# Cross-attention in fp32: one late store split into 125 and 3 lines, and ScalarE's last loop turn written out

## The chip, the core and the metric
The kernel runs on one core of a Trainium2 chip. The metric is the device time of the launch in microseconds (us); the median of three runs before the change is 360.42 us (360.3 to 360.69).

## What is computed
64 batches; in each, 512 rows of x attend to 77 rows of a context, width 512, all in float32:

```python
scores  = jnp.einsum('brd,bfd->brf', H_real, H_fake)   # H_real = x, (64, 512, 512)
weights = jax.nn.softmax(scores, axis=-1)              # H_fake = ctx_1024, (64, 77, 512)
context = jnp.einsum('brf,bfd->brd', weights, H_fake)
return H_real + context
```

## The kernel before
The host lays x and the context out transposed and side by side, so that one batch is one DMA of 128 lines (partitions) of 9472 bytes into `xc_sb`, and its output `out_sb` is 128 lines of 8192 bytes. There are eight buffers of each (UNROLL = 8); batch b uses slot b % 8.

Every engine runs the same sequence of steps t = 0 to 63, each for its own part, and semaphores order them. In step t TensorE turns the context of batch t-1 (line 277), multiplies the scores of batch t (267), turns the probabilities of batch t-1 (287) and multiplies the output of batch t-2 into four PSUM banks (300). ScalarE takes the exponentials (358) and copies turned tiles out of PSUM (323). VectorE (DVE) finds the maximum (416) and adds x to the four chunks of batch t-2 (391), and each add raises `chunk_added`. GpSimd (POOL) normalises and arranges the context.

SyncE issues the loads (159): the load of batch b goes out when all four chunks of batch b-8 are added, since it takes the same slot. The stores of batches 0 to 61 are issued by ScalarE at the end of its step b+2 (348), behind the two copies of `high_ctx`, one DMA of 1 MB each. The last two batches, 62 and 63, are stored by SyncE in four chunks each (172), 128 lines of 2048 bytes per chunk, as the adds come. At its end SyncE waits for each slot's semaphore `stored[s]` (196) to reach 16 times the number of its DMAs; a DMA raises it by 16 in all.

`steps` (helper) writes a number of steps out ahead of the loop (PEEL = 7), then runs a loop of 8 steps per turn (ROUNDS = 7), and writes out the rest. For ScalarE that is steps 0 to 6, a loop over steps 7 to 62, and step 63. `Batch(i, offset)` has the plain step number in `offset` only where a step is written out; within the loop it is 7 to 14, and `index` is computed from the loop's register.

The profile names DMA queues: q1 carries what SyncE issues, q10 what ScalarE issues, q8 and q14 fetch instructions. 16 DMA engines serve them all.

Of the kernel before, what the change touches and what calls it, by code (L numbers as in the profile page):

```python
# [41 lines left out]
P = 128  # L42
UNROLL = 8
Q = 32
H = 64
DMA = 16
# [2 lines left out]
TILES = 4  # L49
CHUNKS = 4  # L50
LINE = 64


class Batch:
# [10 lines left out]

def cross_attention(nc, xcT, outT):
    B, _, W = xcT.shape
    K, T, C = KEYS, TILES, CHUNKS
    R = T * P
# [6 lines left out]
    ROUNDS = (B - 1) // UNROLL  # L76
    assert PEEL >= 3 and ROUNDS >= 3

    with ExitStack() as stack:  # L79
        def sbuf(name, shape, dtype=F32):  # L80
            return stack.enter_context(nc.sbuf_tensor(name, shape, dtype))
# [4 lines left out]
        def semaphore(name):  # L86
            return stack.enter_context(nc.semaphore(name))
# [6 lines left out]
        out_sb = [sbuf(f"out_sb{s}", [P, C * R]) for s in range(UNROLL)]  # L94
# [21 lines left out]
        stored = [semaphore(f"stored{s}") for s in range(UNROLL)]  # L116
# [20 lines left out]
        context_ready = semaphore("context_ready")  # L137
        chunk_added = semaphore("chunk_added")

        def tiles(bank):  # L140
            return bank[:, 0:T * K].rearrange("p (t k) -> p t k", t=T)

        def steps(engine, step, end, peel=PEEL, rounds=ROUNDS):

            for t in range(peel):
                step(0, t)
            with engine.Fori(0, rounds) as i:
                for u in range(UNROLL):
                    step(i, peel + u)
            for t in range(peel + rounds * UNROLL, end):  # L150
                step(0, t)
# [3 lines left out]
        @block.sync  # L155
        def _(sp):
            def load(b):
                if b.offset > 0:
                    sp.dma_start(xc_sb[b.slot][:], xcT[b.index]).then_inc(x_loaded[b.slot], DMA)
                    return  # L160

                sp.dma_start(xc_sb[0][:, T * R:W], xcT[0, :, T * R:W]).then_inc(first_ctx_loaded, DMA)
                for t in range(T):
                    rows = slice(t * R, t * R + R)
                    sp.dma_start(xc_sb[0][:, rows], xcT[0, :, rows]).then_inc(first_loaded[t] if t else x_loaded[0], DMA)

            def store_by_chunk(b):

                for c in range(C):
                    sp.wait_ge(chunk_added, b.index * C + c + 1)  # L170
                    part = slice(c * R, c * R + R)
                    sp.dma_start(outT[b.index, :, part], out_sb[b.slot][:, part]).then_inc(stored[b.slot], DMA)

            def reload(i, t):
                b = Batch(i, t)

                sp.wait_ge(chunk_added, (b.index - UNROLL) * C + C)
                load(b)

            for t in range(UNROLL):  # L180
                load(Batch(0, t))

            rounds = B // UNROLL - 1
            with sp.Fori(0, rounds) as i:
                for u in range(UNROLL):
                    reload(i, UNROLL + u)
            for t in range(UNROLL + rounds * UNROLL, B):
                reload(0, t)

            for t in range(B - 2, B):  # L190
                store_by_chunk(Batch(0, t))

            for s in range(UNROLL):
                by_chunk = s in ((B - 2) % UNROLL, (B - 1) % UNROLL)
                stores = len(range(s, B, UNROLL)) + (C - 1 if by_chunk else 0)
                sp.wait_ge(stored[s], stores * DMA)

        @block.gpsimd
# [46 lines left out]
        def _(pe):  # L245
# [9 lines left out]
            def score(b):  # L255
                if b.offset == 0:
                    pe.wait_ge(first_ctx_loaded, DMA)
                pe.wait_ge(x_loaded[b.slot], b.round * DMA + DMA)
                if b.offset >= 2:

                    pe.wait_ge(exps_ready, b.index - 1)
                for t in range(T):
                    if b.offset == 0 and t > 0:
                        pe.wait_ge(first_loaded[t], DMA)
                    for c in range(C):
                        for h in (slice(0, H), slice(H, P)):
                            last = nc.tensor.matmul(tiles(scores[b.parity])[h, t, :], x_sb[b.slot][:, t, c, h],  # L267
                                                    ctxT_sb[b.slot][:, c, :], start=(c == 0), stop=(c == C - 1))
                last.then_inc(scores_ready, 1)
# [49 lines left out]
        @block.scalar  # L319
        def _(act):  # L320
            def copy(out, in_):

                return nc.scalar.activation(out, in_, ACT.Copy)  # L323

            def high_ctx(b):
                stack0, stack1 = ctx[b.parity]
                act.wait_ge(ctx_turned, b.index + 1)
                if b.offset >= 2:

                    act.wait_ge(context_ready, b.index * C - C)  # L330
                copy(stack0[:], ctx_ps[:])
                copy(stack1[3 * Q:P, :], ctx_ps[0:Q, :]).then_inc(ctx_high_ready, 1)

            def high_probs(b):
                stack0, stack1 = pT[b.parity]
                act.wait_ge(probs_turned, b.index + 1)
                copy(stack1[0:3 * Q, :], pT_ps[0:3 * Q, :])

            def complete_probs(b):
                stack0, stack1 = pT[b.parity]  # L340

                copy(stack1[3 * Q:P, :], pT_ps[0:Q, :])
                copy(stack0[2 * Q:P, :], pT_ps[2 * Q:P, :]).then_inc(probs_high_ready, 1)

            def store(b):

                act.wait_ge(chunk_added, b.index * C + C)
                act.dma_start(outT[b.index], out_sb[b.slot][:]).then_inc(stored[b.slot], DMA)

            def exponentiate(b):  # L350

                act.wait_ge(neg_max_ready, b.index + 1)
                if b.offset >= 2:

                    act.wait_ge(probs_ready, b.index - 1)
                s = b.parity
                for r in range(T):
                    last = nc.scalar.activation(exps[s][:, r, :], tiles(scores[s])[:, r, :], ACT.Exp,  # L358
                                                bias=neg_max[s][:, r:r + 1], accum_out=row_sum[s][:, r:r + 1])
                last.then_inc(exps_ready, 1)  # L360

            def step(i, t):
                if t >= 1:
                    high_probs(Batch(i, t - 1))
                exponentiate(Batch(i, t))
                if t >= 1:
                    complete_probs(Batch(i, t - 1))
                high_ctx(Batch(i, t))
                if t >= 2:
                    store(Batch(i, t - 2))  # L370

            steps(act, step, end=B)
            high_probs(Batch(0, B - 1))
            complete_probs(Batch(0, B - 1))

        @block.vector
        def _(dve):
# [33 lines left out]
            def find_max(b):  # L411
                dve.wait_ge(scores_ready, b.index + 1)
                if b.offset >= 2:

                    dve.wait_ge(exps_ready, b.index - 1)
                nc.vector.tensor_reduce(neg_max[b.parity][:], tiles(scores[b.parity]), AX.X, ALU.max,  # L416
                                        negate=True).then_inc(neg_max_ready, 1)
# [63 lines left out]
```

## Time and profile before

| | us |
|---|---|
| median of the runs | 360.42 |
| the profiled execution | 360.58 |
| its span, first to last instruction | 358.7 |
| TensorE busy (matmul) | 340.2 |
| VectorE busy | 277.4 |
| ScalarE busy | 268.1 |
| GpSimd busy | 116.9 |
| HBM read and written | 77.59 MB and 67.11 MB |

The page cuts the span into 40 slices of 9 us. TensorE's and the DMA engines' rows are both nearly full, so neither row alone says which one sets the time; the starts of the steps, the waits and short stretches near the end do. The granted clock of TensorE is full (2.4 GHz) in all but the last slice. A DMA share is a mean over 16 engines: one engine at work is 0.06. Where a stretch begins and ends within packets, the share can pass 1 a little.

### The profile page before, as it was taken

Reading aid. Unit: us, or ns where it says so; the run is one execution under the profiler, and the core shown is the slowest. Engines: PE = TensorE matmul, PEld = TensorE weight load, DVE = VectorE, ACT = ScalarE, POOL = GpSimd, SP = SyncE. Lnnn points to the kernel's source line nnn. Section 1 sums busy time; section 2 is a strip of 40 time slices with the busy share of each in tenths; the row PEclk is TensorE's granted clock in tenths of the full one; section 3 lists DMA queues with packets and bytes.
Section 4 is the critical chain, followed back from the end, with each engine's and each line's share of the span. In section 5 each row is a group of like instructions: output and inputs, shape, how many; then the busy total and the mean of one; then the engine's idle time right before and its main releaser. Section 6 shows DMA issues by size and latency. Waiting matters only on the chain.

```text
span 358.7 us, 13808 instructions
## 1 busy us (share of the span) xinstructions
PE 340.2 (95%) x5132; PEld 294.3 (82%) x5132; DVE 277.4 (77%) x519; ACT 268.1 (75%) x833; POOL 116.9 (33%) x262
## 2 busy tenths in 40 slices
PE   8899999999999999999999999999999999999972
PEld 6788888888888888888888888887888878878851
DVE  1387888878888888888888888778777787787883
ACT  1787787778778877877787788777687787776860
POOL 1432443344234324433442343242332433423310
PEclk9999999999999999999999999999999999999998
DMA  7999999999999999999999999999999999998466
GB/s 249 430 412 426 422 427 422 423 424 425 429 427 425 427 426 425 426 432 426 427 425 425 428 429 426 425 426 428 426 429 425 427 427 424 428 430 348 164 274 214
DMA packets 19888, 144.93 MB, mean 404 GB/s; under 512 B 2208, under 2 KB 2336, under 8 KB 3872
## 3 DMA queue, kind: packets, MB, share of 16 engines
q1 hardware_dynamic: 10944, 79.70, 53.4%
q10 hardware_dynamic: 8928, 65.02, 43.1%
q8 instruction: 10, 0.16, 0.2%
q14 instruction: 6, 0.05, 0.0%
HBM read 77.59 MB, written 67.11 MB: 403 GB/s over the span
## 4 chain that ended last, share of the span: by engine, by line
PE 60%; DMA 30%; DVE 3%; ACT 3%; issue 2%; POOL 0%; DVEq 0%; ACTq 0%; SPq 0%; POOLq 0%
DMA xc_sb<-xcT 30%; PE scores L267 27%; PE context L300 19%; PE pT_ps L287 7%; PE ctx_ps L277 5%; DVE out_sb L391 2%; ACT exps L358 2%; PE context L249 2%; ACT pT L323 1%; DVE pT L396 0%; POOL probs L224 0%; DVE ctx L396 0%; DVEq L79 0%; ACTq L79 0%; DVE inv_sum L424 0%
## 5 line engine op out<-in xcount | busy, mean ns | idle before, releaser
L323 ACT ACTIVATE pT<-pT_ps 96x512 fp32r<-96x512 f32 (+2 forms) x192 | 113.5, 591 | 69.5 <-PE pT_ps L287 67.2
L391 DVE TENSOR_TENSOR out_sb<-context,xc_sb 128x512 f32<-128x512 f32 x256 | 164.3, 684 | 0.5
L267 PE MATMUL scores<-xc_sb 128*64 128x77 f32 x4096 | 152.6, 231 | 6.5 <-DMA xc_sb<-xcT 6.5
L267 PEld LDWEIGHTS scores<-xc_sb 128*64 128x64 f32 x4096 | 142.6, 136 | 19.3 <-DMA xc_sb<-xcT 11.9
L224 POOL TENSOR_TENSOR probs<-exps,inv_sum 128x308 f32<-128x308 f32 (+1 forms) x128 | 73.6, 598 | 226.3 <-DVE inv_sum L424 144.5
L300 PE MATMUL context<-pT,ctx 128*128 128x512 f32 x512 | 134.2, 404 | 0.8 <-issue 0.8
L300 PEld LDWEIGHTS context<-pT,ctx 128*128 128x128 f32 x512 | 91.4, 189 | 17.9 <-issue 1.2
L358 ACT ACTIVATE exps<-scores,neg_max 128x77 f32<-128x77 f32 x256 | 78.3, 317 | 8.1 <-DVE neg_max L416 8.1
L416 DVE TENSOR_REDUCE neg_max<-scores 128x4 f32<-128x308 f32 x64 | 30.6, 479 | 64.8 <-PE scores L267 64.8
L323 ACT ACTIVATE ctx<-ctx_ps 128x512 fp32r<-128x512 f32 (+1 forms) x128 | 75.7, 591 | 2.3
L358 ACT ACTIVATION_READ_ACCUMULATOR exps<-scores,neg_max 128x1 f32 x256 | 51.1, 200 | 0.0
L396 DVE TENSOR_TENSOR pT<-pT_ps,pT 77x512 fp32r<-77x512 f32 x64 | 43.3, 677 | 1.1 <-ACT pT L323 1.0
L287 PE MATMUL pT_ps<-identity,probs 128*128 128x128 f32 x256 | 41.9, 286 | 2.2 <-DVE pT L396 2.1
L396 DVE TENSOR_TENSOR ctx<-ctx_ps,ctx 77x512 fp32r<-77x512 f32 x64 | 43.3, 677 | 0.7 <-ACT ctx L323 0.6
L277 PEld LDWEIGHTS ctx_ps<-identity,ctx_cols 128*128 128x128 f32 x256 | 31.7, 140 | 9.2 <-POOL ctx_cols L210 0.8
L277 PE MATMUL ctx_ps<-identity,ctx_cols 128*128 128x128 f32 x256 | 38.6, 273 | 0.5 <-DVE ctx L396 0.5
L287 PEld LDWEIGHTS pT_ps<-identity,probs 128*128 128x128 f32 x256 | 26.7, 140 | 8.0 <-POOL probs L224 2.7
L209 POOL COPY ctx_cols<-xc_sb 128x308 f32<-128x308 f32 x64 | 28.6, 448 | 1.6 <-DMA xc_sb<-xcT 1.6
L210 POOL COPY ctx_cols<-xc_sb 128x180 f32<-128x180 f32 x64 | 21.9, 342 | 0.0
L424 DVE RECIPROCAL inv_sum<-row_sum 128x4 f32<-128x4 f32 x64 | 11.4, 178 | 7.2 <-ACT exps L358 2.9
L249 PE MATMUL context<-ones 128*128 128x512 f32 x12 | 5.5, 642 | 1.5 <-DVE ones L379 1.5
L249 PEld LDWEIGHTS context<-ones 128*128 128x128 f32 x12 | 3.8, 327 | 2.4 <-DVE ones L379 1.5
(11 smaller groups left out, 3.9 us busy)
## 6 DMA issues: line engine op xcount, KB each, us to landing
xc_sb<-xcT SPq DMA_DIRECT2D x63, 1184.0 KB, 21.4
outT<-out_sb ACTq DMA_DIRECT2D x62, 1024.0 KB, 18.5
outT<-out_sb SPq DMA_DIRECT2D x8, 256.0 KB, 3.0
xc_sb<-xcT SPq DMA_DIRECT2D x4, 256.0 KB, 4.2
xc_sb<-xcT SPq DMA_DIRECT2D x1, 160.0 KB, 2.3
```

Of the source, the lines that this page charges most:

```text
L209: nc.gpsimd.tensor_copy(cols[:, :, 0:K], source[:])
L210: nc.gpsimd.tensor_copy(cols[:, :, K:K + Z], source[:, :, Q:K]).then_inc(ctx_cols_ready, 1)
L224: last = nc.gpsimd.tensor_tensor(probs[b.parity][:, :, cols], source, scale.to_broadcast(list(source.shape)), ALU.mult)
L267: last = nc.tensor.matmul(tiles(scores[b.parity])[h, t, :], x_sb[b.slot][:, t, c, h], ctxT_sb[b.slot][:, c, :], start=(c == 0), stop=(c == ...
L277: last = nc.tensor.transpose(ctx_ps[:, c * P:(c + 1) * P], ctx_cols[b.parity][:, c, :], identity[:])
L287: last = nc.tensor.transpose(pT_ps[:, t * P:(t + 1) * P], probs[b.parity][:, t, :], identity[:])
L300: last = nc.tensor.matmul(context[c][:], ctx[b.parity][n][:, c * P:(c + 1) * P], pT[b.parity][n][:], start=(n == 0), stop=(n == 1))
L323: return nc.scalar.activation(out, in_, ACT.Copy)
L358: last = nc.scalar.activation(exps[s][:, r, :], tiles(scores[s])[:, r, :], ACT.Exp, bias=neg_max[s][:, r:r + 1], accum_out=row_sum[s][:, r ...
L391: nc.vector.tensor_tensor(out, context[c][:].rearrange("p (t r) -> p t r", t=T), x_sb[b.slot][:, :, c, :], ALU.add).then_inc(chunk_added, 1)
L396: return nc.vector.tensor_tensor(out, value, high.bitcast(F32), ALU.subtract)
L416: nc.vector.tensor_reduce(neg_max[b.parity][:], tiles(scores[b.parity]), AX.X, ALU.max, negate=True).then_inc(neg_max_ready, 1)
```

## The change
`LATE = B - 4` is batch 60. Where the step number equals it, the store is issued as two DMAs, one of lines 0 to 124 (`BULK = P // FEW * FEW`, with FEW = 5) and one of lines 125 to 127. Both raise the same semaphore, so SyncE waits for one DMA more on that slot. The step number is known only in a written out step, so ScalarE's loop has one turn less (6) and its steps 55 to 63 are written out. The other engines' loops stay.

```diff
--- before.py
+++ after.py
@@ -49,6 +49,7 @@
 TILES = 4
 CHUNKS = 4
 LINE = 64
+FEW = 5
 
 
 class Batch:
@@ -137,6 +138,10 @@
         context_ready = semaphore("context_ready")
         chunk_added = semaphore("chunk_added")
 
+
+        BULK = P // FEW * FEW
+        LATE = B - 4
+
         def tiles(bank):
             return bank[:, 0:T * K].rearrange("p (t k) -> p t k", t=T)
 
@@ -192,7 +197,7 @@
 
             for s in range(UNROLL):
                 by_chunk = s in ((B - 2) % UNROLL, (B - 1) % UNROLL)
-                stores = len(range(s, B, UNROLL)) + (C - 1 if by_chunk else 0)
+                stores = len(range(s, B, UNROLL)) + (C - 1 if by_chunk else s == LATE % UNROLL)
                 sp.wait_ge(stored[s], stores * DMA)
 
         @block.gpsimd
@@ -345,7 +350,8 @@
             def store(b):
 
                 act.wait_ge(chunk_added, b.index * C + C)
-                act.dma_start(outT[b.index], out_sb[b.slot][:]).then_inc(stored[b.slot], DMA)
+                for lines in (slice(0, BULK), slice(BULK, P)) if b.offset == LATE else (slice(0, P),):
+                    act.dma_start(outT[b.index, lines], out_sb[b.slot][lines]).then_inc(stored[b.slot], DMA)
 
             def exponentiate(b):
 
@@ -369,7 +375,7 @@
                 if t >= 2:
                     store(Batch(i, t - 2))
 
-            steps(act, step, end=B)
+            steps(act, step, rounds=ROUNDS - 1, end=B)
             high_probs(Batch(0, B - 1))
             complete_probs(Batch(0, B - 1))
```

## Rows read from the trace of the kernel before

**Rows 1.** The page: busy time of each engine, and the DMA in 40 slices.
```profile
PE 340.2 (95%) x5132; PEld 294.3 (82%) x5132; DVE 277.4 (77%) x519; ACT 268.1 (75%) x833; POOL 116.9 (33%) x262
...
DMA  7999999999999999999999999999999999998466
GB/s 249 430 412 426 422 427 422 423 424 425 429 427 425 427 426 425 426 432 426 427 425 425 428 429 426 425 426 428 426 429 425 427 427 424 428 430 348 164 274 214
```

**Rows 2.** Timeline, TensorE, score matmuls of batches 41 to 43 and 61 to 63.
```profile
217.75 2.38 PE L267 MATMUL scores<-xc_sb 128*64 128x77 f32 x64
222.94 2.38 PE L267 MATMUL scores<-xc_sb 128*64 128x77 f32 x64
228.47 2.38 PE L267 MATMUL scores<-xc_sb 128*64 128x77 f32 x64 [0.26 <-DMA xc_sb<-xcT]
...
328.25 2.38 PE L267 MATMUL scores<-xc_sb 128*64 128x77 f32 x64 [0.29 <-DMA xc_sb<-xcT]
333.80 2.38 PE L267 MATMUL scores<-xc_sb 128*64 128x77 f32 x64 [0.31 <-DMA xc_sb<-xcT]
339.33 2.38 PE L267 MATMUL scores<-xc_sb 128*64 128x77 f32 x64 [0.26 <-DMA xc_sb<-xcT]
```

**Rows 3.** Chain that ended last, in order: start us, us, what.
```profile
279.29 26.74 DMA xc_sb<-xcT
...
312.48 26.81 DMA xc_sb<-xcT
...
339.33 2.38 PE scores L267 x64
...
352.44 0.60 DVE out_sb L391
```

**Rows 4.** Stretches: us, busy time of each engine (x), PEclk, DMA share, GB/s.
```profile
100.00:220.00 120.00, 120.00 (x1861) 104.89 (x1856) 99.19 (x184) 96.25 (x300) 41.80 (x93) 1.00 1.01 427
...
333.00:335.00 2.00, 1.69 (x39) 1.45 (x39) 1.91 (x5) 1.93 (x5) 1.09 (x2) 1.00 0.07 26
340.20:341.00 0.80, 0.80 (x30) 0.80 (x27) 0.43 (x1) 0.79 (x2) 0.80 (x3) 1.00 0.13 41
341.00:341.30 0.30, 0.30 (x16) 0.30 (x14) 0.00 (x0) 0.05 (x1) 0.25 (x1) 1.00 1.00 410
344.00:344.40 0.40, 0.40 (x5) 0.35 (x3) 0.32 (x3) 0.38 (x3) 0.00 (x0) 1.00 0.15 61
345.20:346.20 1.00, 0.00 (x0) 0.00 (x0) 0.92 (x2) 0.96 (x3) 0.45 (x2) 1.00 0.06 25
346.50:348.80 2.30, 2.24 (x12) 1.55 (x10) 2.01 (x4) 1.85 (x4) 0.00 (x0) 1.00 1.01 417
351.00:353.00 2.00, 0.63 (x3) 0.19 (x1) 2.00 (x4) 0.00 (x0) 0.00 (x0) 1.00 1.04 355
353.00:355.00 2.00, 0.00 (x0) 0.00 (x0) 0.04 (x1) 0.00 (x0) 0.00 (x0) 1.00 1.05 379
354.00:355.00 1.00, 0.00 (x0) 0.00 (x0) 0.00 (x0) 0.00 (x0) 0.00 (x0) 1.00 1.05 387
355.90:357.90 2.00, 0.00 (x0) 0.00 (x0) 0.00 (x0) 0.00 (x0) 0.00 (x0) 0.50 0.06 25
```

**Rows 5.** Timeline of SyncE's queue; line 172: ns min/median/max, first and last start.
```profile
348.12 5.28 SPq L172 DMA_DIRECT2D outT<-out_sb  x8
...
L172 SPq DMA_DIRECT2D outT<-out_sb x8: 332/333/527, 348.1 to 353.1; - x8
```

**Rows 6.** DMA from 355.9 to 357.9: packets; queue q1: packets, MB, share.
```profile
DMA packets 28, 0.05 MB, mean 25 GB/s; under 512 B 4, under 2 KB 4, under 8 KB 28
...
q1 hardware_dynamic: 28, 0.05, 6.4%
```

**Rows 7.** Waits of SyncE: us in total, times, longest.
```profile
SPq L196 <- DMA outT<-out_sb: 4.7, 2, 2.4
```

**Rows 8.** Timelines: ScalarE's store issues and a wait; VectorE's low part of batch 62.
```profile
334.65 0.34 ACTq L348 DMA_DIRECT2D outT<-out_sb  x1
...
340.19 0.34 ACTq L348 DMA_DIRECT2D outT<-out_sb  x1
...
342.34 0.59 ACT L323 ACTIVATE pT<-pT_ps 96x512 fp32r<-96x512 f32 x1 [1.28 <-PE pT_ps L287]
...
345.56 0.35 ACTq L348 DMA_DIRECT2D outT<-out_sb  x1
...
342.15 0.68 DVE L396 TENSOR_TENSOR ctx<-ctx_ps,ctx 77x512 fp32r<-77x512 f32 x1
```

**Rows 9.** DMA issues, KB, us to landing; from 330:340, 338:345 and 345:347.
```profile
outT<-out_sb ACTq DMA_DIRECT2D x1, 1024.0 KB, 13.5
...
outT<-out_sb ACTq DMA_DIRECT2D x1, 1024.0 KB, 10.6
...
outT<-out_sb ACTq DMA_DIRECT2D x1, 1024.0 KB, 8.0
```

**Rows 10.** Waits of the whole span: us in total, times, longest.
```profile
ACT pT L323 <- PE pT_ps L287: 67.2, 64, 1.3
```

**Rows 11.** Code fetches: queue, packets, MB, share; the page, then 338 to 345.
```profile
q8 instruction: 10, 0.16, 0.2%
q14 instruction: 6, 0.05, 0.0%
...
q8 instruction: 1, 0.02, 0.8%
q14 instruction: 1, 0.01, 0.5%
```

## The prediction

> **What bounds the kernel now.** I read the page's summary first: TensorE is busy 95% of the span and the DMA row shows nines until slice 36, so two resources compete for the middle [rows 1]. Then the score matmuls in order of time. Up to batch 42 they start 5.19 us apart (217.75 to 222.94); from 228.47 on they start 5.53 to 5.55 us apart, and each waits about 0.3 us for a load [rows 2]. So the last 21 steps run at the pace of the loads, and the chain of waits agrees: loads of nearly 27 us each, one behind the other, the last from 312.48 to 339.29 [rows 3].
>
> Which DMA engine that is shows in the stretches where the others rest. From 333.0 to 335.0 the DMA share is 0.07 at 26 GB/s, from 345.2 to 346.2 it is 0.06 at 25 GB/s [rows 4]. One engine of 16 is a share of 0.0625, and in the long full stretch 427 GB/s over 16 engines is 26.7 GB/s for each. One engine works while 15 have nothing to do. I call it the straggler.
>
> It ends the kernel. The last add starts at 352.44 [rows 3] and ends 0.6 us later, the last of eight chunk stores is issued by 353.4 [rows 5], and all 16 engines are full until 355.0; from 355.9 to 357.9 only one moves 2 KB lines, 28 packets in 2 us [rows 4, 6]. SyncE waits 4.7 us at its end for these landings [rows 7]. The span ends at 358.7, 0.8 us after the last packet.
>
> How late is the straggler? The stores that ScalarE issues at 334.65, 340.19 and 345.56 are those of batches 59, 60 and 61 [rows 8]; they land 13.5, 10.6 and 8.0 us later [rows 9], at 348.15, 350.8 and 353.55. These are its own finishes, 2.65 to 2.75 us apart, one per store. The 15 others have done store 60 by 344 (at 344.0 to 344.4 the share is down to 0.15, two engines [rows 4]). So store 60 costs the straggler 2.65 us at a time at which it has none to spare.
>
> **The change, part by part.** (1) Eight steps of ScalarE, those of batches 55 to 62, are written out instead of being the seventh turn of its loop. The same instructions run. Removed are one turn's branch and, per store, the small address instructions that lie beside running work; added is more code to fetch. ScalarE waits 1.28 us in every step for the turned probabilities [rows 8], 67.2 us in all 64 [rows 10], and that hides both. I cost this part at 0. Without that cover it would cost what a fetch takes, below.
>
> (2) A second DMA is issued behind the bulk one. The store's issue takes 0.34 us on ScalarE's queue [rows 8]. A second is 0.34 more behind the 128x512 copy, before the 32x512 copy and the next wait; ScalarE then idles 1.28 us, so 0. What is queued behind it is that small copy, on which DVE's low part for batch 62 waits, and DVE comes to that only at 342.15 [rows 8], so there is slack again. If the dispatch held ScalarE's compute for the full 0.34 us, the idle still covers it.
>
> (3) The 125 lines. No transfer in this trace has a line count that 16 doesn't divide, so its deal over the engines is bounded from both sides. If it were dealt to all 16 as before, nothing changes, 0 us. If all went to one engine, that is 125 x 8 KB at 26.7 GB/s, 0.307 us each, 38.4 us from 341.0, and 22 us or more too late. I take a deal in five shares of 25 lines: the diff's own number is FEW = 5 and BULK is a multiple of it. Three lines go to three engines, one each. The Trainium skill, DMA: Bandwidth & Descriptors, section "Why a DMA increments its semaphore by 16 and not by 1", has it so: the largest k up to 16 that divides the slowest dimension, and the lowest-numbered k engines; that is 5 for 125 and 3 for 3. No row before shows either.
>
> (4) The straggler, where it is none of the five, has 8 lines fewer. Store 61 lands there 2.65 us earlier and its chunk stores behind it too: last packet at 357.9 - 2.65 = 355.3. That is now earlier than the 15 others, which end between 355.0 and 355.9 (the share falls from 1.05 to 0.06 [rows 4]).
>
> (5) What is late next are the five. Their start is as before, 341.0, when the share jumps from 0.13 to 1.00 [rows 4]. From there such an engine has, without a pause:
> 25 lines of 8 KB at 26.7 GB/s, 0.307 each: 7.7 us; the one line of the small DMA (three of the five): 0.3; 8 lines of store 61 at 417/16 = 26.1 GB/s, 0.314 each: 2.5; eight chunk stores of 8 lines of 2 KB each, 64 lines at 379 to 387 GB/s over 16, 24 GB/s, 0.086 each: 5.5; and eleven completion packets, a few ns each: 0.1. Sum 16.1, so the last packet ends at 357.1. The straggler's is at 357.9 now. Gain 0.8 us.
> Is there no pause? At 351 such an engine has still lines of store 61 and seven of eight chunks to do, and the last chunk is there by 354.0 (issued at 353.1 [rows 5], and store 60 takes 0.9 us from 340.19 to its first packets at 341.0 to 341.1). So the queue never runs dry.
>
> Bounds of (5): if chunk lines go at the straggler's solo rate, 28 packets in 2 us with 4 of them completions, 0.082 each, that is 5.2, and the start gains nothing, gain 1.1 us. If they go at 355/16 = 22.2 GB/s, as from 351.0 to 353.0 [rows 4], 0.092 each, 5.9, and the long lines at 0.328 (25 GB/s) 8.2 + 0.3 + 2.6, the sum is 17.1 and the gain is -0.2, so about nothing. I take the middle, since only 6 engines are busy in the first half, and in full stretches 8 KB lines go at 26 GB/s or better.
>
> **The sum.** The profiled execution took 360.58 us (span 358.7); 360.58 - 0.8 = 359.8. It lay 0.16 above the median of the three runs, 360.42; against the median it is 359.6.
>
> **Rivals.**
> A, as above: 359.3 to 360.6, best guess 359.6.
> B, slower: the straggler is one of the five engines. It is still at store 59 when store 60 comes (348.15), and then has 25 lines in place of 8: 17 x 0.307 to 0.328 = 5.2 to 5.6 us more, plus 0.3 if it also gets one of the three. It ends the kernel already, so all is paid: 365.7 to 366.3. It decides by the straggler's number alone: under five, or not. For it: 5 of 16 engines, and the rows don't number them. Against it: no row. A bare count gives 0.31; I set 0.14, by judgement, as a lag that grows over a hundred microseconds looks like a property of one certain engine, and 11 places are open to it. The Trainium skill, the same page, section "Latency and other measured facts", says that engines 7 and 15 are usually slower than the rest, with a root cause that it calls a guess and ties to another kind of queue than these two; by that rule the straggler is spared.
> C, no effect: the 125 lines are dealt to all 16 engines. Then 360.4. Chance 0.04.
> D, code fetch. The queue q8 fetches 16 KB at a time, q14 8 KB; between 338 and 345 one packet of each runs [rows 11]. TensorE's fetch at its loop's end comes at about 340.7, just ahead of store 60. The engine that served it still had lines of store 60 at 344.0 to 344.4, beside the straggler (share 0.15 for two), and by 345.2 only the straggler is left: some 0.6 to 1.2 us late. It ends nothing now; if it is one of the five, the new last engine ends 1.2 us later, 358.3, and the gain turns to +0.4. Or ScalarE's added code is fetched through the straggler while it still loads: 8 KB is 0.3 us off the gain. 360.1 to 360.9. Chance 0.12, two thirds of it within 0.2%. The Trainium skill, Runtime: NRT & Kernel Launch, section "Instruction fetch mechanics", warns that a taken branch outside the fetched pages stalls the engine; written out code has one such branch less, which speaks for part (1) at 0.
> E, the 125 lines go to one engine: 22 us or more slower, 382 and up. Chance 0.02.
> A keeps 0.68.
>
> **How the numbers follow.** 0.2% is 0.72 us, about what a measurement of this kernel can tell from no change. In A the best guess is a gain of 0.8 with bounds 1.1 and -0.2, so I give two thirds of A, 0.45, to faster and 0.23 to same. Same is 0.23 + 0.04 (C) + 0.08 (D) = 0.35. Slower is 0.14 (B) + 0.02 (E) + 0.04 (D) = 0.20. The range takes in A's bounds, C and the near part of D, 0.80 in all: 359.2 to 360.6. B and E lie outside.
>
> **What would show it.** Right, step by step: score matmuls to batch 63 at the same times within 0.3 us; two issues of the store of batch 60 behind each other at 340.2; from 344 to 346 the DMA share 0.37 (six engines) in place of 0.06 to 0.15; store 60 landing 8 to 9 us after its issue in place of 10.6; after 355.9 three to five engines at work (share 0.2 to 0.3) and no packet after 357.3. If the share in 344 to 346 is 0.31 (five, the straggler among them) and a single engine works past 360, B is right. If it is 0.06, C. If 60 lands 38 us after its issue, E. What makes the prediction wrong otherwise is a pace of 2 KB lines on the five that is slower than 0.092 us, or a stall of ScalarE at its loop's end above 1.3 us that delays the loads of batches 61 to 63.

## The result and the profile after

The change makes the kernel slower: 366.66 us median (365.81 to 368.29, 5 runs) against 360.54 (360.3 to 360.75, 5 runs), a ratio of 1.0175 with a 95% interval of 1.0151 to 1.0199. The profiled execution took 368.29 us with a span of 366.4, 7.7 us over the one before; it is the slowest of the five, 1.6 us above their median, so lengths read from it are those of a long execution.

The page after: busy time, DMA in 40 slices of 9.2 us, and the code fetches. It answers to [rows 1, 11].

```profile
PE 340.0 (93%) x5132; PEld 294.4 (80%) x5132; DVE 277.4 (76%) x519; ACT 267.7 (73%) x833; POOL 116.6 (32%) x262
...
DMA  8999999999999999999999999999999999985462
GB/s 264 427 405 425 425 422 425 421 427 426 424 427 428 425 428 426 428 426 424 427 430 425 426 426 429 425 427 426 430 424 425 429 427 425 428 372 233 165 240 79
...
q8 instruction: 10, 0.16, 0.2%
q14 instruction: 7, 0.06, 0.0%
```

TensorE's work is the same (340.2 before). The full stretch ends at about the same place, and behind it the DMA row lasts longer. q14 fetched one 8 KB block more than before (7 for 6), which would fit ScalarE's longer code; the trace doesn't say whose block it is.

The chain that ended last, which answers to [rows 3]: start us, us, what.

```profile
312.12 26.82 DMA xc_sb<-xcT
338.99 2.38 PE scores L272 x64
...
352.10 0.60 DVE out_sb L397
```

Up to the last add this execution runs as the one before, 0.3 us ahead of it: the last load lands at 338.94 (339.29 before), the scores of batch 63 start at 338.99 (339.33), the last add at 352.10 (352.44). All of the loss lies after the compute. What ScalarE issues (timeline, answers to [rows 8]):

```profile
339.70 0.54 ACTq L354 DMA_DIRECT2D outT<-out_sb  x1
...
340.27 0.25 ACTq L354 DMA_DIRECT2D outT<-out_sb  x1
...
345.22 0.36 ACTq L354 DMA_DIRECT2D outT<-out_sb  x1
```

Two issues behind each other for the store of batch 60, and store 61 at its usual time. Then the stretches, with the columns of [rows 4]. The first line is of the profile before, for the stretch from 349 to 353; the rest are of the profile after:

```profile
349.00:353.00 4.00, 2.08 (x8) 1.42 (x8) 4.00 (x7) 0.00 (x0) 0.00 (x0) 1.00 0.90 317
...
343.00:345.60 2.60, 1.23 (x8) 0.81 (x6) 2.52 (x6) 2.54 (x9) 1.15 (x2) 1.00 0.31 129
344.00:346.00 2.00, 0.30 (x4) 0.11 (x2) 1.78 (x4) 1.95 (x4) 1.15 (x2) 1.00 0.34 139
349.00:351.00 2.00, 1.79 (x8) 1.42 (x8) 2.00 (x5) 0.00 (x0) 0.00 (x0) 1.00 0.62 203
351.00:353.00 2.00, 0.29 (x2) 0.00 (x0) 1.70 (x3) 0.00 (x0) 0.00 (x0) 1.00 0.77 296
355.90:357.90 2.00, 0.00 (x0) 0.00 (x0) 0.00 (x0) 0.00 (x0) 0.00 (x0) 0.50 0.46 169
362.00:365.50 3.50, 0.00 (x0) 0.00 (x0) 0.00 (x0) 0.00 (x0) 0.00 (x0) 0.50 0.07 25
```

From 343.0 to 345.6 the share is 0.31, five engines: four that began with the 125 lines at once and a fifth, the straggler, which is still at older stores. That is the sign that the prediction wrote down for rival B; with the straggler outside the five it would be six, 0.37. In the prediction's own stretch, 344 to 346, the share is 0.34, between the two signs; it lies near 0.31 up to 345.6 and rises only behind it, with store 61 issued at 345.22. At the end one engine alone works from 362.0 to 365.5 at 25 GB/s, as one did from 355.9 to 357.9 before. SyncE waits for it (wait, us in total, times, longest), 7.0 us in place of 4.7 [rows 7]:

```profile
SPq L201 <- DMA outT<-out_sb: 7.0, 4, 3.1
```

One thing is new. SyncE's issues of the chunk stores (line 177; ns min/median/max, first and last start) took a median of 0.33 us before [rows 5] and now take 1.39:

```profile
L177 SPq DMA_DIRECT2D outT<-out_sb x8: 348/1388/1881, 347.8 to 357.5; - x8
```

The last chunk store is issued at 357.5 in place of 353.1, 4.4 us late. From 349 to 353 the DMA share is 0.70 on average, where it was 0.90 before. But the last packet comes 8 us behind that issue, and for its last 3.5 us and more one engine works alone: its backlog ends the kernel, not the late issues that all engines share.

### The profile page after: what moved, and what is told of

Same layout as the page of the kernel before. It is cut to its first block, busy times and chain, and to the rows that moved or that the text cites. A ratio compares the mean times of both kernels' runs of the same rounds, so it can differ in the third digit from the quotient of the medians.

```text
span 366.4 us, 13774 instructions
## 1 busy us (share of the span) xinstructions
PE 340.0 (93%) x5132; PEld 294.4 (80%) x5132; DVE 277.4 (76%) x519; ACT 267.7 (73%) x833; POOL 116.6 (32%) x262
## 4 chain that ended last, share of the span: by engine, by line
PE 57%; DMA 31%; DVE 3%; ACT 3%; issue 2%; SPq 1%; DVEq 0%; ACTq 0%
DMA xc_sb<-xcT 31%; PE scores L272 27%; PE context L305 19%; PE pT_ps L292 7%; PE ctx_ps L282 4%; DVE out_sb L397 2%; ACT exps L364 2%; ACT pT L328 1%; SPq L170 0%; DVE pT L402 0%; DVE ctx L402 0%; ACTq L80 0%; DVEq L80 0%; SPq L167 0%; DVE inv_sum L430 0%
## 5 line engine op out<-in xcount | busy, mean ns | idle before, releaser
L292 PEld LDWEIGHTS pT_ps<-identity,probs 128*128 128x128 f32 x256 | 26.7, 140 | 7.7 <-POOL probs L229 1.9
```

The costliest lines, as they stand in the source:

```text
L292: last = nc.tensor.transpose(pT_ps[:, t * P:(t + 1) * P], probs[b.parity][:, t, :], identity[:])
```

## The experiments

Theory B, as in the prediction: the straggler is one of the five engines that the 125 lines go to, and its 17 extra lines are the loss. After the first four experiments (the written out turn alone, 112 + 16, 68 + 60 and 34 + 80 + 14 lines) it was narrowed to theory F: it is the fifth of them, the one that a share for five engines adds to a share for four. Rivals: the written out steps cost (U); that a store is split costs (S, N); few engines with many lines cost by contention, whichever they are (P); a loaded engine makes up for its lines when it has time (L). Theory C in the two runs with parts of lines is about lines dealt anew; it isn't the prediction's rival C. The experiments are told by question and not in the order in which they were run. In what follows the kernel before took 360.5 to 360.74 us in the same comparisons, and each kernel has the written out turn. The diffs show the lines that set the split; with them changes the number of DMAs that SyncE waits for. How many engines a DMA gets is taken from the rule that the prediction cites; the traces show counts of busy engines and don't number them.

**The written out turn alone.**

```diff
-                for lines in (slice(0, BULK), slice(BULK, P)) if b.offset == LATE else (slice(0, P),):
+                for lines in (slice(0, 128),) if b.offset == LATE else (slice(0, P),):
```

> Only the written out turn of ScalarE; the store of batch 60 is one DMA of 128 lines again. Theory B (the straggler is one of the five engines, and its 17 extra lines are the whole loss): 360.4 to 360.7, no change from before. Rival U (the written out steps, or their code fetch, carry part of the loss): 361.5 or more.

360.63 us, ratio 0.9997 (0.9985 to 1.001). Rival U falls, and the part of the change that the prediction cost at 0 costs 0 within that interval. The end looks as before (the second stretch answers to the last of [rows 4]); the first stretch is there to compare with what follows:

```profile
341.00:343.00 2.00, 2.00 (x17) 1.67 (x12) 1.79 (x4) 1.22 (x6) 0.00 (x0) 1.00 0.89 365
355.90:357.90 2.00, 0.00 (x0) 0.00 (x0) 0.00 (x0) 0.00 (x0) 0.00 (x0) 0.50 0.07 26
```

**Two DMAs, but even shares.**

```diff
...
+                for lines in (slice(0, 112), slice(112, 128),) if b.offset == LATE else (slice(0, P),):
```

> The store of batch 60 as two DMAs of 112 and 16 lines, so as many DMAs as in the change, but 7 + 1 lines for every engine. Theory B: 360.4 to 360.8, since no engine gets more than its 8 lines. Rival S (that a store is split at all, with a second issue and a second completion, costs): over 361.5.

362.13 us, 1.004 (1.0026 to 1.0054). Not expected, and over the 361.5 of rival S: every engine has its 8 lines and still 1.6 us are lost. The stretches, ScalarE's issues and SyncE's issues:

```profile
341.00:343.00 2.00, 2.00 (x22) 1.70 (x19) 1.56 (x3) 0.62 (x2) 0.00 (x0) 1.00 1.02 299
355.90:357.90 2.00, 0.00 (x0) 0.00 (x0) 0.00 (x0) 0.00 (x0) 0.00 (x0) 0.50 0.72 270
357.90:359.70 1.80, 0.00 (x0) 0.00 (x0) 0.00 (x0) 0.00 (x0) 0.00 (x0) 0.50 0.06 25
```

```profile
L354 ACTq DMA_DIRECT2D outT<-out_sb x3: 348/357/2228, 339.7 to 345.6; - x3
```

```profile
L177 SPq DMA_DIRECT2D outT<-out_sb x8: 332/1076/1259, 348.2 to 355.5; - x8
```

From 341 to 343 all engines are busy (1.02) but move 299 GB/s, 18 each; in the run with one whole store it was 365 GB/s at 0.89, 26 each. The short issues are gone too: the second one of ScalarE takes 2.2 us, SyncE's median is 1.08, and eleven or twelve engines are still at work from 355.9 to 357.9 (0.72), where only the straggler was. Behind them one engine works alone until 359.7, so the last engine too ends later than before, by 1.8 us in these two executions. So is it the second DMA, or the lines being dealt anew (which line goes to which engine changes with the number of lines in a DMA)? The same store in two DMAs of all 128 lines, half of each line's bytes:

```diff
-                for lines in (slice(0, BULK), slice(BULK, P)) if b.offset == LATE else (slice(0, P),):
-                    act.dma_start(outT[b.index, lines], out_sb[b.slot][lines]).then_inc(stored[b.slot], DMA)
+                parts = 2 if b.offset == LATE else 1
+                wide = C * R // parts
+                for c in range(parts):
+                    part = slice(c * wide, c * wide + wide)
+                    act.dma_start(outT[b.index, :, part], out_sb[b.slot][:, part]).then_inc(stored[b.slot], DMA)
```

> The store of batch 60 as two DMAs of all 128 lines, half a line (4 KB) each: as many DMAs as 112 + 16 lines, and each engine keeps the lines that it has in the kernel before. Theory C (the 1.6 us that 112 + 16 lines cost come from engines that read each other's part of the memory, since lines are dealt anew): 360.4 to 360.8, and no DMA issue over 0.6 us. Rival N (the number of DMAs or of packets waiting on the straggler costs): near 362, with issues of 1 us and more.

360.59 us, 1.0006 (0.9991 to 1.002), as theory C had it, and SyncE's issues are at their old 0.33 us. But ScalarE's second issue takes 1.88 us, where theory C said none over 0.6 and rival N said 1 us and more:

```profile
337.94 1.88 ACTq L357 DMA_DIRECT2D outT<-out_sb  x1
...
L177 SPq DMA_DIRECT2D outT<-out_sb x8: 332/332/523, 345.7 to 350.6; - x8
```

One engine works alone at the end again, here 353 to 355 in a profile whose steps near the end came some 2.5 us earlier:

```profile
353.00:355.00 2.00, 0.00 (x0) 0.00 (x0) 0.00 (x0) 0.00 (x0) 0.00 (x0) 0.50 0.07 28
```

With four DMAs of quarter lines:

> The store of batch 60 as four DMAs of all 128 lines, a quarter of a line (2 KB) each; each engine keeps its lines and gets 32 short packets for 8 long ones. Theory C: 360.5 to 361 (32 x 0.082 in place of 8 x 0.31 is 0.1 us more). Rival N: more than with two halves, issues on ScalarE's queue of 2 us and more, and 362 or more.

361.01 us, 1.0015 (1.000 to 1.003), at the upper end of the range of theory C, and SyncE's issues stay short (median 0.33 us); ScalarE's second issue took 1.2 us. So what rival N said of the time falls, and a long issue on ScalarE's queue goes with either kind of split. More DMAs cost 0.1 us (two) and 0.5 us (four), both within their intervals, and lines dealt anew (7 + 1 per engine) cost about 1.6. In that run the packets are slower and SyncE's issues longer; how the 1.6 us divide between the two is not shown. Nor is it shown that engines then read each other's part of the memory, as the theory said.

**Four engines or five.** Two kernels: in the first, four engines get 17 lines in one DMA; in the second, five do. The engine that is in the five and not in the four has 4 lines of the store in the first kernel and 20 in the second (17 + 2 + 1).

```diff
...
+                for lines in (slice(0, 68), slice(68, 128),) if b.offset == LATE else (slice(0, P),):
...
+                for lines in (slice(0, 85), slice(85, 113), slice(113, 128),) if b.offset == LATE else (slice(0, P),):
```

> The store of batch 60 as 68 lines (17 each on the lowest four engines) and 60 lines (4 each on fifteen). Theory B with the straggler among the lowest four: it gets 21 lines in place of 8, 13 x 0.31 = 4.0 us more, 364.4 to 365.5, with a single engine at work at the end. Theory B with the straggler being the fifth: 4 lines in place of 8, about 1.2 us less, 359.1 to 359.6. Rival P (five or four loaded engines slow each other down, whichever they are, and no straggler is needed): at the end four engines work side by side, 362 to 364.

> The store of batch 60 as 85 lines (17 each on five engines), 28 (2 each on fourteen) and 15 (1 each on fifteen). It is the twin of the split into 68 and 60 lines, which took 360.69 us: there four engines had 17 lines each, here a fifth has them too. Theory F (the straggler is the fifth engine of the row, and its lines are the loss): it gets 20 lines in place of 8, 12 x 0.31 = 3.7 us more, 364.1 to 365.5, and one engine works alone at the end. Rival P (no engine is special, many lines on few engines cost by contention): near the run with four, 360.5 to 362.

Four: 360.69 us, 1.0007 (0.9997 to 1.0016). Five: 365.69, 1.0143 (1.0111 to 1.0175). The fifth engine's 16 more lines are worth 5.0 us, 0.31 each. Theory F had said 364.1 to 365.5 for five; it is 0.2 over. The stretches with four, then with five:

```profile
343.80:345.80 2.00, 0.48 (x5) 0.24 (x3) 1.94 (x4) 1.93 (x5) 1.15 (x2) 1.00 0.32 131
355.90:357.90 2.00, 0.00 (x0) 0.00 (x0) 0.00 (x0) 0.00 (x0) 0.00 (x0) 0.50 0.58 216
357.40:358.10 0.70, 0.00 (x0) 0.00 (x0) 0.00 (x0) 0.00 (x0) 0.00 (x0) 0.50 0.06 23
```

```profile
360.00:363.00 3.00, 0.00 (x0) 0.00 (x0) 0.00 (x0) 0.00 (x0) 0.00 (x0) 0.50 0.07 25
```

With four, 343.8 to 345.8 shows 0.32: four loaded engines and the straggler, five. From 355.9 to 357.9 the share is 0.58, nine engines on average, and one is alone only for the last 0.7 us. With five, one engine works alone from 360 to 363. Rival P had said 360.5 to 362 for five, so it falls, and the straggler is the engine that joins when a share for four becomes one for five. The expectation for four (359.1 to 359.6 where the straggler is the fifth) missed by 1.1 to 1.6 us. SyncE's issues are long again, the last one at 354.8 in place of 353.1, and that may be what ate up the straggler's relief:

```profile
L177 SPq DMA_DIRECT2D outT<-out_sb x8: 353/850/1588, 347.8 to 354.8; - x8
```

Two engines with 17 lines, the rest spread over more:

> The store of batch 60 as 34 lines (17 each on the lowest two engines), 80 (5 each on all sixteen) and 14 (1 each on fourteen). Straggler among the lowest two: 23 lines in place of 8, 15 x 0.31 = 4.7 us more, 365.1 to 366. Straggler the third to fifth: 6 lines in place of 8, 0.6 us less, 359.7 to 360.0. Rival P: two loaded engines at the end, 361 to 363.

361.3 us, 1.002 (1.0008 to 1.0031). The 4.7 us don't come, so the straggler is not one of the two; but the time is 1.3 us or more above the 359.7 to 360.0 expected for that case, and slower than before, not faster. The number lies in rival P's 361 to 363, its sign does not show: at the end one engine works, not two, and SyncE's issues are long here as well.

```profile
357.70:358.50 0.80, 0.00 (x0) 0.00 (x0) 0.00 (x0) 0.00 (x0) 0.00 (x0) 0.50 0.07 28
...
L177 SPq DMA_DIRECT2D outT<-out_sb x8: 353/867/1419, 348.2 to 355.2; - x8
```

**The case that was forecast.** 92 lines on four engines (23 each) and 36 on twelve (3 each) spare the straggler and load others with 26 lines, as the prediction's sum assumed.

```diff
...
+                for lines in (slice(0, 92), slice(92, 128),) if b.offset == LATE else (slice(0, P),):
```

> The store of batch 60 as 92 lines (23 each on the lowest four engines) and 36 (3 each on twelve). By theory F the straggler is spared as the prediction assumed: 3 lines in place of 8. If the prediction's own sum for loaded engines holds (26 lines of 0.307 us, 8 lines of store 61, 64 short lines), the last packet is at 357.1 and the time 359.7. If instead the longer issues of the chunk stores, seen in every run that split by lines, set the end, 360.4 to 362. By rival P above, four engines with 23 lines are nearly as bad as five with 25: 363 or more.

362.12 us, 1.0046 (1.0033 to 1.006). That is 2.4 us above the sum's 359.7, and 0.1 above the range for long issues of the chunk stores.

```profile
341.00:343.00 2.00, 2.00 (x46) 1.87 (x43) 0.86 (x3) 0.69 (x3) 0.87 (x3) 1.00 0.53 176
344.00:346.40 2.40, 1.21 (x8) 0.79 (x6) 2.32 (x6) 2.34 (x9) 1.15 (x2) 1.00 0.32 133
357.00:358.00 1.00, 0.00 (x0) 0.00 (x0) 0.00 (x0) 0.00 (x0) 0.00 (x0) 0.50 0.95 356
358.60:359.20 0.60, 0.00 (x0) 0.00 (x0) 0.00 (x0) 0.00 (x0) 0.00 (x0) 0.50 0.19 68
```

```profile
L177 SPq DMA_DIRECT2D outT<-out_sb x8: 353/1070/1594, 348.7 to 356.6; - x8
```

From 341 to 343 eight to nine engines (0.53) move 176 GB/s, 21 each in place of the 26.7 of the prediction's full stretch. From 344.0 the few loaded ones go at full pace (0.32, 133 GB/s, 26 each). The issues of SyncE take a median of 1.07 us, the last starts at 356.6 in place of 353.1, and from 357 to 358 15 engines are still full. The chunk stores come late for all, and keep 15 engines busy past the 357.1 at which the sum had the last packet. From 358.6 to 359.2 three engines (0.19) are still at work; they may be loaded ones, so their part in the end is not shown.

**The same splits four steps earlier.** The store of batch 56, at 317 us, is some 30 us ahead of the chunk stores.

```diff
-        LATE = B - 4
+        LATE = (B - 8,)
...
-                for lines in (slice(0, BULK), slice(BULK, P)) if b.offset == LATE else (slice(0, P),):
+                for lines in (slice(0, 68), slice(68, P)) if b.offset in LATE else (slice(0, P),):
```

> The split into 68 lines (17 each on the lowest four engines) and 60 (4 each on fifteen), but of the store of batch 56, four steps earlier; batch 60 is stored whole. Theory F (the straggler is the fifth engine): it has 4 lines less, 1.2 us off its end, and the four loaded engines have some 12 us of lead on it in which to do 13 lines (4 us) more. If the long issues of the chunk stores came from a line split close ahead of them, they are gone: 359.3. If a line split slows SyncE's issues whenever it was made, or a loaded engine becomes the last: 360.4 to 361.5.

359.37 us (10 runs), 0.9969 (0.9954 to 0.9985): 1.1 to 1.4 us faster than the kernel before, as expected. SyncE's issues are short again and the 16 engines are full from 351 to 353. In its profile the last load comes earlier, the scores of batch 63 start at 337.90 (339.33 before, [rows 2]), the last chunk is issued at 351.6 (353.1), and one engine is still the last, alone from 354 to 356. In one execution that alone would prove little, since the steps of the run with half lines also came early without a gain in its median; the ten runs carry it. SyncE's issues, TensorE's scores of batch 63, and the stretches:

```profile
L177 SPq DMA_DIRECT2D outT<-out_sb x8: 332/332/511, 346.7 to 351.6; - x8
```

```profile
337.90 2.38 PE L272 MATMUL scores<-xc_sb 128*64 128x77 f32 x64 [0.25 <-DMA xc_sb<-xcT]
```

```profile
351.00:353.00 2.00, 0.00 (x0) 0.00 (x0) 0.61 (x2) 0.00 (x0) 0.00 (x0) 0.98 1.06 352
354.00:356.00 2.00, 0.00 (x0) 0.00 (x0) 0.00 (x0) 0.00 (x0) 0.00 (x0) 0.50 0.08 31
```

The same for batches 56 and 57 (`LATE = (B - 8, B - 7,)`):

> The same split of the stores of batches 56 and 57. Theory F: 8 lines off the straggler, 2.5 us; then the 15 others set the end, 2.0 us earlier than now: 358.4 to 359.0. If a line split slows the issues whenever it was made: 361 to 363.

358.2 us (357.73 to 359.93, 10 runs), 0.994 (0.9921 to 0.9958). This beats both kernels, the one before by 2.2 us by the ratio (2.5 by the medians) and the change by 8.5, and lies 0.2 under the expected 358.4 to 359.0. Its profiled execution, 359.3 us, is one of its longer ones. In it the compute ends as before, with the last add at 352.40 (352.44), and the span is still 1.2 us shorter (357.5 for 358.7): this is the straggler's relief without a shift of the steps. The engines now end nearly side by side, and SyncE's issues are somewhat long:

```profile
352.40 0.60 DVE out_sb L397
...
354.00:355.00 1.00, 0.00 (x0) 0.00 (x0) 0.00 (x0) 0.00 (x0) 0.00 (x0) 0.87 1.03 383
355.00:356.50 1.50, 0.00 (x0) 0.00 (x0) 0.00 (x0) 0.00 (x0) 0.00 (x0) 0.50 0.39 146
```

```profile
L177 SPq DMA_DIRECT2D outT<-out_sb x8: 349/640/951, 348.1 to 353.3; - x8
```

And the change's own 125 and 3 lines, for batch 56:

```diff
+        LATE = (B - 8,)
...
+                for lines in (slice(0, 125), slice(125, P)) if b.offset in LATE else (slice(0, P),):
```

> The change's own split, 125 and 3 lines, moved to the store of batch 56. Theory F: the straggler pays 17 lines here as there, since it is never without work after it: 5.3 us, 365.7 to 367, one engine at work at the end. Rival L (a loaded engine has time to make up for it when the split comes early, the straggler is not among the five): 360.4 to 361.5.

365.76 us, 1.0149 (1.0131 to 1.0167), as expected, 5.0 us over its comparison of 360.74. Rival L falls. With over 40 us to go the straggler doesn't make up for the 17 lines. The loads don't wait for them either: the scores of batch 63 start at 338.17, no later than before (339.33 [rows 2]), so the extra lines are paid only at the end. From 357 to 362 one engine works alone, and SyncE's issues are 0.83 us in the median:

```profile
338.17 2.38 PE L272 MATMUL scores<-xc_sb 128*64 128x77 f32 x64 [0.29 <-DMA xc_sb<-xcT]
...
357.00:362.00 5.00, 0.00 (x0) 0.00 (x0) 0.00 (x0) 0.00 (x0) 0.00 (x0) 0.50 0.06 25
```

```profile
L177 SPq DMA_DIRECT2D outT<-out_sb x8: 348/831/942, 347.0 to 353.2; - x8
```

## Why the prediction was wrong

The step that failed is the choice of A over B, that is, point (4)'s condition "where it is none of the five". The straggler is one of them: 0.31 of the DMA share from 343.0 to 345.6, one engine alone at the end, 5.0 us between four and five engines with 17 lines. The bare count had been 0.31, and I took it down to 0.14 by a judgement that no row bore. So the forecast gain of 0.8 us became a loss of 6.1. The Trainium skill, DMA: Bandwidth & Descriptors, section "Latency and other measured facts", names engines 7 and 15 as the usually slower ones and ties its guess at a cause to another kind of queue. Here the slow one is in the set of five that the 125 lines go to, by the 5.0 us and the shares above, and the prediction's own rule for that set is the lowest-numbered engines; the measurement decides.

Point by point:
- What bounds the end of the kernel: right. The last add comes within 0.4 us of the same time in both, and one engine's backlog ends the kernel. The same split costs 6.1 us late (batch 60) and 5.0 early (batch 56), near the price of 17 lines, and relief early pays (the splits of batches 56 and 57).
- (1) and (2), the written out turn and the second issue: right at 0 in the time; 0.07 us for the turn alone and 0.09 with a second issue of half lines, both inside their intervals. The second issue's length of 0.34 us did not hold: it took 0.25 us in the change, but 1.88 with half lines and 2.2 with 112 and 16.
- (3) five shares of 25: right, as far as the counts show. The same page of the Trainium skill, section "Why a DMA increments its semaphore by 16 and not by 1", has a rule by which 125 lines go to 5 engines and 68 to 4. The traces agree: five engines are at work in either case (0.31 and 0.32), with 125 lines five loaded ones of which one is the straggler, with 68 four loaded ones and the straggler beside them.
- Rival B's price, 5.2 to 5.6 us or 5.5 to 5.9 with one of the three lines, was worked out as 365.7 to 366.3 (its terms give 365.6 at the low end); the median is 366.66, 6.1 over. For batch 56 the same 17 lines cost 5.0 us, 0.295 each. The intervals of the two ratios overlap, so the 1 us between them may be noise; if it is real, the place close ahead of the chunk stores would be the first thing to look at.
- (5), the sum for loaded engines that spare the straggler, was also wrong, by itself. It gave 359.7 and its own experiment (26 lines for its 25 + 1) took 362.12. The terms "8 KB lines at 26.7 GB/s" and "the last chunk is there by 354.0" failed. Lines dealt anew went at 18 to 21 GB/s per engine where many engines were at work, and SyncE's chunk issues stretched from 0.33 to over 1 us, so the last came 3.5 us later (0.6 of it because that execution's first chunk was late already, 348.7 for 348.1). I had taken the rates from stretches in which every engine moves its own 8 lines. So even with the straggler at another place the change would hardly have gained; that is an inference from this run and the one with 68 lines, which stayed at 360.69.
- Rival D, code fetch: the trace shows one more 8 KB block, and the run with the written out turn alone no cost.

What stays open: why SyncE's issues stretch. Two and four DMAs of all 128 lines don't do it, though ScalarE's own second issue is long there too; line splits of batch 60 do, and a split of batch 56 does it only where the straggler (0.83 us) or two times four engines (0.64) are left with more. Nor is it shown how much of the time in the line splits of batch 60 these issues cost. Also open is what makes the straggler slow.

## What to carry to other kernels

Ahead of any edit that gives DMA engines unequal shares, find out which engine ends last and whether it is in the set: a count of engines in the tail, by the DMA share, and one split for k and one for k + 1 engines tell it. Lines added to an engine that ends last cost their full time, at both places tried here (batch 56 and batch 60). Lines taken off it paid at batches 56 and 57, where the other engines still had lead, and not at batch 60, close to the last stores. A chance that no row bears on should stay at the bare count.

## What had not been expected of the hardware

- One DMA engine, in the set that a share for five uses and not in the set for four, is slower than the rest: in the kernel before it finishes store 60 at 350.8, where 14 others are done by 344 and the last other by 345.2 [rows 4, 9]. The three profiles that load it (125 + 3 lines for batch 60 and for batch 56, and 85 + 28 + 15) show one engine alone at the end, at 25 GB/s. The last two of these ran on different chips.
- From 341 to 343 a store whose lines were dealt anew went at 18 (112 + 16 lines) and 21 GB/s (92 + 36) per busy engine, against 26 for the whole store; over all such splits of batch 60 it was 15 (85 + 28 + 15: 160 GB/s at a share of 0.66) to 22 (the change: 111 at 0.31); cut within the lines, it kept 25 (halves, 281 at 0.71 from 338.6 to 340.6) and 23 (quarters, 282 at 0.77).
- An issue of a 256 KB store on SyncE's queue, 0.33 us long, took a median of 0.85 to 1.39 us and up to 1.9 behind line splits of batch 60. The DMA engines were less busy meanwhile (share 0.70 from 349 to 353 in the profile after, 0.90 before), with finished chunks waiting to be stored.
- An issue that long on ScalarE's queue did not hold up ScalarE's work: with half lines a copy of 0.58 us started at 337.96, 0.02 us after the issue of 1.88 us began.

```profile
337.96 0.58 ACT L328 ACTIVATE ctx<-ctx_ps 32x512 fp32r<-32x512 f32 x1
```
